# Matmul operands moved to a common offset modulo 512 bytes in SBUF

## The edit

It reorders small buffers and adds two that nothing uses (skip_small, 320 bytes a partition, and skip_shift, 224). With the same count of 32-byte units, every buffer that a matmul reads as weights or as moving data then begins at offset 0 modulo 512. No instruction is added or removed, and no size of a used buffer changes.

```diff
@@ the shared buffers
         M.nt = sb("nt", [P, NB], F32)
+        M.rowany = sb("rowany", [P, NB], F32)
+        sb("skip_small", [P, 80], F32)
         M.pj = [pb(f"pj{i}") for i in range(4)]
...
             M.maskneg = sb("maskneg", [P, TOK], BF16, with_context)
-            M.rowany = sb("rowany", [P, NB], F32, with_context)
             M.qk_hi = sb("qk_hi", [P, 2, KT * DH0], F32R, with_context)
...
         M.shift = sb("shift", [P, 1], I32)
+        sb("skip_shift", [P, 56], F32)
@@ setup_phase
         gated = sb("gated", [P, NB, D], F32, local)
-        mean_sq = sb("mean_sq", [P, NB], F32, local)
...
-        g_sb = sb("g_sb", [P, 4], F32, local)
...
         v1T = sb("v1T", [P, TOK], F32, local)
+        mean_sq = sb("mean_sq", [P, NB], F32, local)
+        g_sb = sb("g_sb", [P, 4], F32, local)
@@ attention1_phase
         probT = sb("probT1", [P, 2, W], F32, local)
+        v_at = slice(P - DH1, P)
+        vwin = sb("vwin", [P, 2, NB, P + BAND - DH1], F32, local)
         nmax = sb("nmax1", [P, 4, REP1], F32, local)
         rsum = sb("rsum1", [P, 4, REP1], F32, local)
-        v_at = slice(P - DH1, P)
-        vwin = sb("vwin", [P, 2, NB, P + BAND - DH1], F32, local)
```

## The computation

```python
x = x + tanh(g_xattn[0]) * L0_xattn(layernorm(x), ctx, mask, ...)  # 32 heads of 128, keys and values from ctx
x = x + tanh(g_ffn[0])   * L0_ffn(layernorm(x), ...)               # NF4-quantised and restored weights, 1376 hidden
x = x + tanh(g_xattn[1]) * L1_xattn(layernorm(x), ctx, ctx, ...)   # 32 heads of 16, 8 key/value heads
x = x + tanh(g_ffn[1])   * L1_ffn(layernorm(x), ...)               # 4-bit GPTQ weights, 1376 hidden

# L0_xattn: RMS norm, then
h_q, h_k, h_v = x @ w_q.T, kv @ w_k.T, kv @ w_v.T
score = softmax(where(m, h_q @ h_k.T + position_bias, -inf))
return hidden_states + (score @ h_v) @ w_out.T

# both FFNs
return (silu(x @ w_gate) * (x @ w_up)) @ w_down
```

## Where the time went without the edit

| | |
|---|---|
| time, median of 3 runs | 1616.21 us |
| span of the profiled execution | 1611.1 us |
| mean granted TensorE clock | 0.974 |
| TensorE matmul busy | 1498.7 us, 93% |
| TensorE weight load busy (overlaps) | 1232.2 us, 76% |
| VectorE busy | 1193.7 us, 74% |
| ScalarE busy | 838.8 us, 52% |
| GpSimd busy | 449.8 us, 28% |

### Profiler output for the unedited kernel

How to read it: one execution, slowest core, us unless ns; L and a number is a source line. 1 busy time by engine, 2 the same in 40 slices (tenths; PEclk the granted TensorE clock), 3 DMA queues, 4 the chain that set the end, 5 groups by cost and what they waited for, 6 DMA issues and landing times. The chain is left out here.

```text
span 1611.1 us, 25958 instructions
## 1 busy us (share of the span) xinstructions
PE 1498.7 (93%) x7452; PEld 1232.2 (76%) x7484; DVE 1193.7 (74%) x2342; ACT 838.8 (52%) x1949; POOL 449.8 (28%) x425
## 2 busy tenths in 40 slices
PE   4879999999999999999999996999988999699999
PEld 3657887878878888878788885888767788477777
DVE  7588788798888888887997977222554886878843
ACT  5276475575665664764755754231324897133221
POOL 4322332333143243223332420000015554033300
PEclk8899999999999999999999997999999999899999
DMA  4411310301212112103003103120003442133201
GB/s 166 175 38 41 99 46 20 111 33 61 70 52 77 41 46 85 54 25 111 33 27 104 39 7 111 59 76 1 1 9 105 101 97 62 42 112 101 64 14 40
DMA packets 72637, 102.91 MB, mean 64 GB/s; under 512 B 13648, under 2 KB 39632, under 8 KB 72528
## 3 DMA queue, kind: packets, MB, share of 16 engines
q1 hardware_dynamic: 63920, 84.73, 17.0%
q0 software_dynamic: 2560, 8.39, 1.8%
q10 hardware_dynamic: 6080, 8.98, 1.5%
HBM read 86.15 MB, written 13.83 MB: 62 GB/s over the span
## 5 line engine op out<-in xcount | busy, mean ns | idle before, releaser
L202 DVE SCALAR_TENSOR_TENSOR ncode<-nsign,ncode 128x512 f32<-128x512 bf16 (+1 forms) x462 | 373.5, 808 | 60.7 <-ACT nsign L640 29.8
L640 ACT ACTIVATE nsign<-nnorm 128x512 bf16<-128x512 f32 x480 | 285.2, 626 | 69.2 <-DVE ncode L202 62.1
L1624 PE MATMUL pj<-xT_hi,wT_hi 128*128 128x512 f32 x352 | 142.6, 405 | 15.2 <-DVE wT_lo L1528 7.9
L582 POOL CAST qk_hi<-raw_qk 128x512 fp32r<-128x512 f32 x64 | 47.9, 748 | 383.7 <-PE pj L818 369.7
L1626 PE MATMUL pj<-xT_hi,wT_lo 128*128 128x512 f32 x352 | 139.6, 396 | 0.0
L1625 PE MATMUL pj<-xT_lo,wT_hi 128*128 128x512 f32 x352 | 139.1, 395 | 0.0
L648 ACT ACTIVATE prob<-prob,nmax 128x128 f32<-128x128 f32 x256 | 99.3, 389 | 52.1 <-DVE nmax L745 52.1
L816 PE MATMUL pj<-cT_hi,qk_hi 128*128 128x512 f32 x264 | 111.0, 420 | 0.2 <-ACT V L612 0.2
L771 DVE SCALAR_TENSOR_TENSOR acc<-pj,tg,acc 128x512 f32<-128x512 f32 x128 | 93.3, 745 | 21.7 <-PE pj L818 21.7
L816 PE MATMUL pj<-v_hi,cT_hi 128*128 128x512 f32 x256 | 102.7, 401 | 6.5 <-ACT V L612 6.5
L816 PE MATMUL pj<-xT_hi,qk_hi 128*128 128x512 f32 x264 | 105.1, 398 | 2.5 <-POOLq L592 1.8
(11 more groups left out here) (216 smaller groups left out, 3598.3 us busy)
## 6 DMA issues: line engine op xcount, KB each, us to landing
raw_qk<-in_wqk SPq DMA_DIRECT2D x32, 512.0 KB, 4.3
nraw<-in_nf_src POOLq DMA_DIRECT2D x32, 256.0 KB, 4.1
raw_o<-in_wo SPq DMA_DIRECT2D x32, 256.0 KB, 2.7
raw_v<-in_wv SPq DMA_DIRECT2D x32, 256.0 KB, 4.1
nf_dq<-nraw ACTq DMA_DIRECT2D x32, 256.0 KB, 2.2
raw<-nf_dq SPq DMA_DIRECT2D x32, 256.0 KB, 3.2
raw_first<-in_gq SPq DMA_DIRECT2D x18, 256.0 KB, 2.7
k1d_hi<-k_dram SPq DMA_DIRECT2D x32, 128.0 KB, 2.8
```

What stands on the lines that cost most here:

```text
L202: return dve.scalar_tensor_tensor(code, sign, float(NF4_CODE[k + 1]), code, op0=ALU.min, op1=ALU.max)
L582: pool.tensor_copy(dst, src).then_inc(s_whi, 1)
L640: act.activation(nsign[:, k % 4, :], nnorm[:, c % 2, :], ACT.Sign, bias=-nf4_threshold(lev)).then_inc(s_nsign, 1)
L1624: pe.matmul(bank, hi, M.xT_hi[:, k, half(j)], start=(k == 0), stop=False)
```

## A guess before measuring

It took TensorE to bound the kernel nearly everywhere. Terms of 14.5 us, plus some 3 us of possible gains and about as much lost to VectorE waits, made net 14 us: 1602 us, most likely 1594 to 1611.

## Measured

Change in run time: -0.38%.

The kernel takes 1609.58 us after the change (median of four runs, 1608.05 to 1610.54) against 1615.53 us before (four runs, 1613.5 to 1616.36). The ratio is 0.9962 with a 95% interval of 0.9948 to 0.9976, so about 6 us faster. The sign was as forecast and the time is inside the range, but the gain is less than half of the 14 us that the sum gave.

The account below looks back on a forecast made before the run.

Parts of the forecast that it names:

- The sign: Whole kernel: faster, chance 0.84; within 0.2% had 0.1 and slower 0.06.
- the sum: Per matmul saved times count over v, k, first FFN gate and up, second FFN down: 14.5 us, net 14 us.
- That the pace depends on the two offsets: First attention's matmul trains: equal offsets (o·a) take 226.5 ns a matmul, unequal ones (v·cT) 233.3 ns.
- That it is the difference and not the position: FFN products: dn·hs, both at 160, shows 390 ns; unequal pairs show 395, so only the offset difference counts.
- the quick pace: All matmul pairs: each begins at offset 0 after the change and was expected to run at the equal-offset pace.
- The FFN terms: First FFN gate and up, 528 x 5 = 2.6 us; second FFN down, 264 x 5 = 1.3 us saved.
- The loop's term: First attention's loop: v saves 768 x 6.8 = 5.2 us and k 792 x 6.8 = 5.4 us, on TensorE's path.
- later waits for VectorE: VectorE, at 85% of the first attention's loop, may take back about 3 us through later waits.
- further small gains: The q projections, the second attention and the second gate and up may add some 3 us.
- The rival of the prediction: First attention's loop gains nothing; each of eight turns loses about half a microsecond, 1620 us; slower had chance 0.06.

## Afterwards

### Why the prediction was right in sign and over twice too large

The main cause of the measured outcome: TensorE's long matmuls became quicker in nearly every stage that had unequal offsets, but over half of the saving lies in the first attention's loop, and there mostly in the part of each turn whose length VectorE's work sets, so it became waiting. With only the first attention's buffers moved the kernel took 1615.23 us against 1614.76 before, a ratio of 0.9999 (0.9990 to 1.0008). With VectorE's work in that loop cut, the same change of offsets saved 13.7 us instead of 6.

- **That the pace depends on the two offsets: right.** The prediction read from the trace before that a train whose weights and moving data begin at one offset runs at 227 ns a matmul and one with unequal offsets at 233. After the change the v train runs at 227.1 ns (233.3 before), the second FFN's down product at 226.8 (233.3), and the first FFN's gate and up at 227.5 (233.4). Two trains of later stages came only to 228.6 and 229.0, though the quick pace was expected for all.
- **That it is the difference and not the position: right.** The first FFN's down product had both operands at the same offset before and after, but at another one; it stayed at 227.6 ns.
- **The FFN terms: right, a little small.** 2.6 and 1.3 us were forecast for the first FFN's gate and up and the second FFN's down product, 3.9 together; the timelines show 3.0 and 1.7 us, 4.7 together.
- **The loop's term: the step that failed.** The prediction put down 10.6 us for the values and keys of the first attention and called them "all on TensorE's path", because TensorE was busy 177.89 of 180 us there and VectorE 153.82. It allowed some 3 us for later waits for VectorE, and booked 3 us of further small gains against that. The measured value of the term is next to nil: six turns took 670.09 us before and 669.34 after. The wait of TensorE for the normalised probabilities rose from 16.1 to 23.8 us in its place. The term was also sized a little high: k was given the 6.8 ns that v showed, and its train gained 5.0 (233.1 to 228.1 ns).
- **What holds a turn.** Once a turn VectorE waits for TensorE's output projection. From there VectorE's work leads to the last probabilities that TensorE waits for, and from there TensorE runs without a recorded wait to the next output projection. One turn in the timeline of the kernel before, then of the one after (start us, duration us, instruction, in brackets the idle time before it and what ended it):

```profile
184.61 0.75 DVE L771 SCALAR_TENSOR_TENSOR acc<-pj,tg,acc 128x512 f32<-128x512 f32 x1 [2.72 <-PE pj L818]
...
245.55 0.33 PE L863 MATMUL tp<-ident,prob 128*128 128x128 f32 x1 [1.45 <-DVE prob L757]
...
296.70 0.75 DVE L771 SCALAR_TENSOR_TENSOR acc<-pj,tg,acc 128x512 f32<-128x512 f32 x1 [2.72 <-PE pj L818]
```

```profile
184.23 0.75 DVE L773 SCALAR_TENSOR_TENSOR acc<-pj,tg,acc 128x512 f32<-128x512 f32 x1 [2.65 <-PE pj L820]
...
245.46 0.33 PE L865 MATMUL tp<-ident,prob 128*128 128x128 f32 x1 [0.54 <-DVE prob L759]
...
296.35 0.75 DVE L773 SCALAR_TENSOR_TENSOR acc<-pj,tg,acc 128x512 f32<-128x512 f32 x1 [2.64 <-PE pj L820]
```

VectorE's part took 60.94 us before and 61.23 after, and VectorE is busy in about 90% of it; TensorE's part took 51.15 and 50.89. All 96 v matmuls of the turn run in VectorE's part, with 48 of the 96 of q and 36 of the 96 of k. What TensorE saved on these ended in its wait; only the saving on the others could shorten the turn.
- **Why the busy shares misled.** Before the change TensorE's only recorded waits inside the loop (200 to 860 us) were 12 waits of 12.0 us in all, every one for VectorE's probabilities. Small as they were, they showed what held a turn. VectorE is busy 565.67 of those 660 us, 86%; the rest are its own waits and hand-overs, so a share under 100% was no sign of room. With three quarters of the columns of 14 in 15 of the steps by which VectorE restores the first FFN's weights left out, TensorE had no recorded wait left there and the turn fell to 108.1 us with the old offsets, 3.6 us below the 111.7 of before (part of it is clock: the granted clock of that stretch was 1.00 instead of 0.99). With the common offset as well it fell to 107.0 us, so the quicker pace was worth 1.07 us a turn once nothing held TensorE up.
- **The rival of the prediction, a TensorE that waits more, loses its clock and gives a kernel of 1620 us, did not come.** The granted clock of the stretch from 200 to 860 us was 0.99 before and after. Something of it shows in the loop's last turn, as told below.
- **The stage of the second FFN's gate and up** gave nothing either (139.12 and 139.09 us). TensorE waits there for VectorE's hT 12 times before and after, 7.1 and 7.4 us, and it is the stage with the smallest change of pace (229.4 to 228.6 ns).

What stays open is about 2 us. The two halves of the change, each run alone, sum to about 4 us of the 6; the intervals meet. Two places where profiled executions differed by as much can be named. With only the rest moved, the second FFN's down product to the end took 65.65 us at a granted clock of 0.97, where the whole change took 64.05 at 1.00, though the train ran at 226.8 ns in both. And the last turn of the loop took 123.6 us before, 126.8 after and 125.3 with the loop's offsets left as before. In it TensorE waited for the transfer of the restored weights 8.3, 9.7 and 9.9 us and for the probabilities 1.8, 3.1 and 1.8 us, and the granted clock between 910 and 930 us was 1.00, 0.91 and 1.00: after the change it fell after a wait of 2.6 us. With only the first attention moved the last turn showed the same wait and the same 0.91. These are single executions of each kernel, so how often it happens is not shown.

### What to carry to other kernels

Start-to-start times in a train of equal matmuls show whether operand placement matters: compare trains of the same shape at the same granted clock. Unequal offsets cost 1 to 3% of the pace here, and a few hundred bytes of padding removed most of it. Before a saving on the busiest engine is booked, look at the waits that this engine still has in the stage: if each turn of a loop holds a short wait for the same other engine, that engine sets the part of the turn that ends in the wait, and a saving made inside that part goes into the wait, even at 98% busy. So ask in which part the quickened work lies. The value of such a saving can be measured by cutting the other engine's work with and without the change.

### What the runs showed of the hardware

The pace of a train of 128x512 float32r matmuls, each with its own 128x128 weight load, depends on where weights and moving data begin relative to each other. Mean time between two starts of one train in ns, worked out from the traces before and after, from starts under 250 ns apart, so without waits and stretches of lower clock (offsets modulo 512 bytes, counted from xT; in the built program all stand 128 bytes further):

```
train (weights, moving)       offsets before     before   after (all equal)
a, o     first attention      192, 192           227.0    226.8
hs, dn   first FFN down       160, 160           227.6    227.6
qk, xT   first attention q    192, 0             229.5    227.0
w, xT    second attention q   448, 0             229.0    226.8
qk, cT   first attention k    192, 160           233.1    228.1
cT, v    first attention v    160, 192           233.3    227.1
wT, xT   first FFN gate, up   160, 0             233.4    227.5
xT, dn   second FFN down      0, 448             233.3    226.8
wT, xT   second FFN gate, up  448, 0             229.4    228.6
xT, w    second att. output   0, 448             233.4    229.0
```

The other kernels repeat it: with only the first attention moved its trains run at 227 to 228 ns and wT, xT at 233.3; with only the rest moved it is the reverse, 229.5 to 233.3 and 227.4. The same two offsets can cost differently by role: 448 as weights against 0 shows 229.0 and 229.4, 448 as moving data against 0 shows 233.3 and 233.4. That 512 bytes is the period is not shown: no pair here differs by 256, and the figures would fit offsets modulo 256 as well. The mechanism was not looked for. The page "SBUF — State Buffer" of the Trainium skill (Operand start alignment) asks only that an operand start at a multiple of its element size, and calls this a matter of legality, not of speed; all the operands here keep it, at either pace.

VectorE's total in the loop hardly moved, but single operations did. Groups of VectorE over the whole span (busy us, mean ns), before and then after:

```profile
L757 DVE TENSOR_SCALAR prob<-prob,rsum 128x128 f32<-128x128 f32 x256 | 78.9, 371 | 2.3
...
L187 DVE TENSOR_TENSOR nnorm<-nraw,nrec 128x512 f32<-128x512 f32 x32 | 28.2, 880 | 1.1
```

```profile
L759 DVE TENSOR_SCALAR prob<-prob,rsum 128x128 f32<-128x128 f32 x256 | 66.8, 324 | 2.3
...
L189 DVE TENSOR_TENSOR nnorm<-nraw,nrec 128x512 f32<-128x512 f32 x32 | 33.7, 1054 | 1.1
```

The addresses of these buffers do not seem to be the reason: the operations that meet no busy GpSimd have the same mean before and after, 282 ns for prob and 692 for nnorm. Those with over half their time under a GpSimd operation have means of 853 to 1520 ns, and their number changed (prob 39 to 19, nnorm 8 to 14), which fits engines that meet at other moments. "SBUF — State Buffer" of the Trainium skill (Who interferes with whom) says that a VectorE instruction contends with GpSimd for a shared pair of ports when it reads two SBUF inputs, against a GpSimd instruction that reads SBUF, or when it runs in a mode of two ports, where the second to issue blocks. The longer overlapped operations agree with that, nnorm with its two inputs above all; in which mode prob ran is not shown.
